# Axial attention: row maxima taken from the stacked scores instead of from scores by query

### What does this kernel compute?

```python
xg = group_norm(x, G=32)                        # statistics over all rows
xn = layer_norm(xg) * ln_g + ln_b               # per token, 128 channels
q, k, v = split_heads(xn @ Wq, xn @ Wkv)        # 8 heads of 32; q scaled by 32**-0.5
attn = softmax(einsum('bhid,bhjd->bhij', q, k)) # 128 x 128 for each row and head
out = einsum('bhij,bhjd->bhid', attn, v)
out = (out * sigmoid(xn @ Wg + bg)) @ Wo + bo
return x + out
```

### What does the change do?

The scores by query are gone. The stacked scores are computed first (`raw_scores`), VectorE takes their maximum over keys with a reduction that turns 32 x 32 blocks, and what is left (four groups of partitions) is turned by TensorE and combined by VectorE (`combine_max`), which also writes the shift's operand. The shift is added to the scores last; then sums and products with `v` of the pair before follow. The sums go to 4 rows of each quarter of the partitions, so the first turn has 128 columns instead of 512; the inverses go to SBUF instead of PSUM. Rows 0 to 7 have no stacks: their scores are the sum of four products of 32 partitions for each block (`strips`), and their DMAs are left out. The output is added and stored half a step later.

```diff
-WARM_UPS = (2, 6, 4, 4)
-FIRST_GN = 5
+WARM_UPS = (2, 6, 4)
+FIRST_GN = 2
+STRIP_STEPS = 2
...
 find_max(pair, n):
-    nc.vector.reduce_max(row_max[:, quads, 0:PAIR * HG], score_ps[:, quads], AX.X).then_inc(max_sb, 1)
+    nc.vector.tensor_reduce(row_max[:, quads, 0:SUM_BLOCKS],
+                            score_ps[:, quads].rearrange("p r k (c t) -> p r (k c) t", c=SUB),
+                            AX.X, ALU.max, apply_transpose=True).then_inc(max_sb, 1)
+def combine_max(pair):
+    dve.wait_ge(max_ps, pair + 1)
+    nc.vector.reduce_max(max_cols[:], turned_max.rearrange("p (n l) -> p l n", n=SUB), AX.X)...
+    nc.vector.tensor_tensor(neg_max[:]..., max_cols[:]..., sub_mask[:]..., ALU.mult).then_inc(negmax_sb, 1)
...
+def raw_scores(it, b, half):
+    ...
+    for n, quads in enumerate(HALVES):
+        ...
+            pe.wait_ge(probs_sb, 2 * pair - 1 + n)
+        done = (strips if uses_strips(it) else stacks)(b, half, range(QUADS)[quads])
+        done.then_inc(raw_score_ps, 1)
+def strips(b, half, heads):
+    for k in range(HEAD_ROWS):
+        for n, (qp, kp) in enumerate(zip(Q_PARTS, K_PARTS)):
+            for r in heads:
+                done = nc.tensor.matmul(score_ps[:, r, k], qk_part[dims, b, kp, g, tok],
+                                        qk_part[dims, b, qp, g, tok], start=k == 0 and n == 0, ...)
...
 sum_probs:
-    for r in range(QUADS):
-        done = nc.tensor.matmul(sum_ps[q].rearrange("p g t -> p (g t)"), twos[:],
-                                probs[:, pb, r].rearrange("p k t -> p (k t)"), start=True, stop=True)
+    for k in range(HEAD_ROWS):
+        for r in range(QUADS):
+            done = nc.tensor.matmul(to[q, :], sum_cols[:, k], probs[:, pb, r, k], start=k == 0,
+                                    stop=k == HEAD_ROWS - 1)
...
 TensorE, step(it, b):
-    scores_by_query(it, b, 0, 0); project_out(2 * it - 2, 0); scores_by_query(it, b, 0, 1)
-    sum_probs(it - 1, 1, 1); transpose_x(it + 2, b); project_v(1 - b, 0)
-    transpose_max(2 * it); attend(it - 1, 1 - b, 1, 1); project_v(1 - b, 1)
-    scores(it, b, 0); project_gates(1 - b, 0..1)
-    scores_by_query(it, b, 1, 0); project_out(2 * it - 1, 1); scores_by_query(it, b, 1, 1)
-    sum_probs(it, 0, 0); project_qk_part(it + 2, b, 0, 0); transpose_max(2 * it + 1)
-    attend(it, b, 0, 0); project_qk_part(it + 2, b, 0, 1); scores(it, b, 1); project_qk(it + 2, b, 1)
+    raw_scores(it, b, 0); project_out(2 * it - 3, 1); transpose_x(it + 2, b)
+    project_v(b, 0, work_b); project_v(b, 1, work_a); transpose_max(2 * it); project_gates(b, 0..1)
+    shift(2 * it); sum_probs(it - 1, 1, 1); attend(it - 1, 1 - b, 1, 1)
+    raw_scores(it, b, 1); project_out(2 * it - 2, 0); project_qk_part(it + 2, b, 0, 0..1)
+    transpose_max(2 * it + 1); project_qk(it + 2, b, 1)
+    shift(2 * it + 1); sum_probs(it, 0, 0); attend(it, b, 0, 0)
...
 ScalarE, step(it, b), second pair:
-    take_qk(it + 2, 0, 0); take_max(2 * it + 1); upper_part(it + 2, b, 0, 0); take_qk(it + 2, 0, 1)
-    softmax_exp(2 * it + 1, 1, 0..1); take_qk(it + 2, 1, 0..1)
+    xt_upper(it + 2, b); take_gates(it, b, 1)
+    take_qk(it + 2, 0, 0); take_qk(it + 2, 0, 1); upper_part(it + 2, b, 0, 0); upper_part(it + 2, b, 0, 1)
+    take_qk(it + 2, 1, 0); upper_part(it + 2, b, 1, 0)
+    softmax_exp(2 * it + 1, 1, 0..1); take_qk(it + 2, 1, 1)
...
 VectorE, step(it, b), second pair:
-    find_max(2 * it + 1, 0); add_residual(it - 1, 1, 1); find_max(2 * it + 1, 1); invert(2 * it)
-    gate(it, b, 0, 0)
+    invert(2 * it - 1); find_max(2 * it + 1, 0..1); add_residual(it - 1, 0, 0)
+    gate_attention(it - 1, 1 - b, 1); combine_max(2 * it + 1); divide_by_sums(2 * it - 1, 1)
...
 VectorE and GpSimd, start:
+first_lower_parts(0); find_max(0, 0..1); ...; first_lower_parts(1)       # VectorE, lower parts of steps 0 and 1
+group_norm(2, 0); layer_norm(2, 0); group_norm(3, 1)                     # GpSimd, were VectorE's
-pool_stacks(0, 0); lower_part(1, 1, 0..1, 0..1); pool_stacks(1, 1)       # GpSimd
```

More of the change, by code:

```diff
@@ L233, in has_fourth, with from_step @@
             return not is_int(it) or it < STEPS - 4
-        def has_prev(it):
-            return not is_int(it) or it > 0
+        def from_step(it, first):
+            return not is_int(it) or it >= first
         def xt_bank(it):
@@ L286, in store @@
                 sp.dma_start(out_rows[:, bass.ds(PAIR * pair, PAIR), :], y_sb[:, buf]).then_inc(y_stored[buf], 16)
[L288 to L293, removed]
-            def step(it, b):
-                if has_prev(it):
+            def step(it, b):
+                if from_step(it, STRIP_STEPS - 1) and has_next(it):
+                    copy_stacks(it + 1, 1 - b)
+                if from_step(it, 2):
+                    store(2 * it - 3, 1)
+                if from_step(it, 1):
                     store(2 * it - 2, 0)
-                    if has_next(it):
-                        copy_stacks(it + 1, 1 - b)
-                    store(2 * it - 1, 1)
             steps_of(sp, step)
-            for pair in (2 * STEPS - 2, 2 * STEPS - 1):
+            for pair in (2 * STEPS - 3, 2 * STEPS - 2, 2 * STEPS - 1):
                 store(pair, pair % 2)
@@ L475, in take_v @@
             def take_v(it, b, half):
+                banks = (work_a, work_b) if is_int(it) and it == 0 else (work_b, work_a)
                 act.wait_ge(v_ps, 2 * it + half + 1)
@@ L523, in _, with first_step @@
-            act.wait_ge(wscale, 9)
-            def step(it, b):
[L526 to L530, removed]
+                    first_upper_part(0, g, j)
+            take_xt(1)
+            take_v(0, 0, 0)
+            take_v(0, 0, 1)
+            xt_upper(1, 1)
+            act.wait_ge(wscale, 9)
+            def first_step():
+                for half in range(2):
+                    softmax_exp(0, 0, half)
+                for g in range(HG):
+                    for j in range(2):
+                        first_upper_part(1, g, j)
+                for g in range(HG):
+                    take_gates(0, 0, g)
+                take_xt(2)
+                for half in range(2):
+                    softmax_exp(1, 1, half)
+                xt_upper(2, 0)
+                take_qk(2, 0, 0)
+                take_qk(2, 0, 1)
+                upper_part(2, 0, 0, 0)
+                upper_part(2, 0, 0, 1)
+                take_qk(2, 1, 0)
+                upper_part(2, 0, 1, 0)
+                take_qk(2, 1, 1)
@@ L531, in step @@
+            def step(it, b):
+                if is_int(it) and it == 0:
+                    return first_step()
+                second = has_second(it)
+                if has_next(it):
+                    upper_part(it + 1, 1 - b, 1, 1)
                 if second:
                     take_xt(it + 2)
[L533 to L539, removed]
@@ L540, in step @@
-                if late:
-                    upper_part(it + 1, 1 - b, 1, 1)
+                for half in range(2):
+                    take_v(it, b, half)
+                take_gates(it, b, 0)
+                if not second:
+                    take_gates(it, b, 1)
                 for half in range(2):
                     softmax_exp(2 * it, 0, half)
-                if nxt:
-                    take_gates(it + 1, 1 - b, 0)
                 if second:
                     xt_upper(it + 2, b)
-                if nxt:
-                    take_gates(it + 1, 1 - b, 1)
@@ L551, in step @@
[L551 removed]
+                    take_gates(it, b, 1)
                     take_qk(it + 2, 0, 0)
[L553 to L554 removed]
+                    take_qk(it + 2, 0, 1)
                     upper_part(it + 2, b, 0, 0)
[L556 removed]
+                    upper_part(it + 2, b, 0, 1)
+                    take_qk(it + 2, 1, 0)
+                    upper_part(it + 2, b, 1, 0)
                 for half in range(2):
@@ L559, in step @@
                 if second:
-                    for j in range(2):
-                        take_qk(it + 2, 1, j)
+                    take_qk(it + 2, 1, 1)
             steps_of(act, step)
@@ L695, in gate_attention @@
-            def gate_attention(it, b, half):
+                nc.vector.reciprocal(inv_t[:], sum_t[:, :, 0:HEAD_ROWS].rearrange("p c k -> p k c")).then_inc(
+                    sums_inverted, 1)
+                dve.wait_ge(sums_inverted, pair + 1)
+                nc.vector.transpose(inv_sb[:].rearrange("p g t -> p (g t)"),
+                                    inv_t[:].rearrange("p k (c a) -> p (k c) a", a=1).to_broadcast(
+                                        [P, SUM_BLOCKS, DIM_HEAD])).then_inc(inverses_back, 1)
@@ L766, in _, with first_lower_parts @@
             scale_of_exp()
-            for n in range(2 * HG):
-                g, j = divmod(n, 2)
-                dve.wait_ge(qk_hi, n + 1)
-                nc.vector.tensor_tensor(qk_part[:, 0, 2 * j + 1, g], first_qk_banks[n], qk_part[:, 0, 2 * j, g],
-                                        ALU.subtract).then_inc(first_lo, 1)
-            first_group_norm(2)
```

(214 more changed lines are left out.)

246 lines of the change are left out of this document (115 added, 131 removed).

### What did one profiled run look like?

The page is one execution under the profiler, slowest core; times in us unless marked ns, Lnnn a source line. Parts: engine busy times, 40 slices in busy tenths (PEclk is TensorE's granted clock), DMA queues, the critical chain, the costliest instruction groups (busy, mean ns, idle before and its releaser), DMA issues.

```text
span 325.1 us, 9807 instructions
## 1 busy us (share of the span) xinstructions
PE 298.9 (92%) x3754; PEld 212.6 (65%) x3754; DVE 242.7 (75%) x474; ACT 199.3 (61%) x324; POOL 196.7 (61%) x186
## 2 busy tenths in 40 slices
PE   2667888999999999999999999999999999999873
PEld 1556656576767676776667676767676767666552
DVE  2498977696878878786869686869687786666874
ACT  0102568676767677776768676767676777765340
POOL 7004589778694949495868586776859473444000
PEclk9997999999999999999999999999999999999999
DMA  5950086617474666657483829292938475665701
GB/s 171 293 141 0 3 218 153 149 31 177 104 177 119 149 143 144 146 122 169 97 182 87 199 65 205 63 204 63 203 85 181 111 163 131 140 155 117 178 18 32
DMA packets 36582, 42.99 MB, mean 132 GB/s; under 512 B 5392, under 2 KB 22416, under 8 KB 36560
## 3 DMA queue, kind: packets, MB, share of 16 engines
q1 hardware_dynamic: 34672, 40.65, 54.4%
q0 software_dynamic: 480, 1.31, 1.5%
q10 hardware_dynamic: 1408, 0.72, 0.8%
HBM read 4.92 MB, written 4.19 MB: 28 GB/s over the span
## 4 chain that ended last, share of the span: by engine, by line
PE 78%; DVE 8%; POOL 6%; DMA 3%; issue 3%; ACT 1%; SPq 0%; DVEq 0%; POOLq 0%
PE work_a L876 14%; PE work_b L876 13%; PE attn_ps L977 10%; PE attn_ps L986 9%; PE score_ps L948 9%; PE sum_ps L960 9%; PE score_ps L924 6%; DMA x_sb<-in_x 3%; PE score_ps L940 3%; PE work_a L863 2%; DVE ch_stats L635 2%; POOL stack L268 2%; POOL qk_part L385 1%; POOL ln_rstd L360 1%; PE score_ps L835 1%
## 5 line engine op out<-in xcount | busy, mean ns | idle before, releaser
L385 POOL TENSOR_TENSOR qk_part<-qk,qk_part 128x512 f16<-128x512 f32 x60 | 69.7, 1163 | 70.4 <-ACT qk_part L465 70.4
L686 DVE TENSOR_REDUCE row_max<-score_ps 128x8 bf16<-128x1024 f32 x64 | 77.9, 1219 | 40.5 <-PE score_ps L924 40.5
L489 ACT ACTIVATE probs<-score_ps,exp_scale 128x1024 f32<-128x1024 f32 x64 | 67.9, 1113 | 9.2 <-PE score_ps L948 9.2
L465 ACT CAST qk_part<-qk 128x512 f16<-128x512 f32 x60 | 37.7, 633 | 0.0
L986 PE MATMUL attn_ps<-wo_sb,og 128*128 128x128 f32 x240 | 34.7, 288 | 0.0
L977 PE MATMUL attn_ps<-probs,v_sb 128*32 128x128 f32 x1024 | 34.6, 276 | 0.0
L948 PE MATMUL score_ps<-stack 128*128 128x128 f16 x512 | 34.2, 220 | 0.0
L700 DVE SCALAR_TENSOR_TENSOR gated<-gate_t,attn_ps 128x512 f32<-128x512 f32 x32 | 22.0, 688 | 16.2 <-PE attn_ps L977 15.0
L960 PE MATMUL sum_ps<-probs,twos 128*32 128x512 f32 x256 | 34.1, 605 | 0.0
L461 ACT COPY qk<-work_b 128x512 f32<-128x512 f32 x30 | 17.6, 586 | 25.4 <-PE work_b L876 25.4
L986 PEld LDWEIGHTS attn_ps<-wo_sb,og 128*128 128x128 f32 x240 | 29.0, 191 | 3.1
(11 more groups left out here) (145 smaller groups left out, 621.5 us busy)
## 6 DMA issues: line engine op xcount, KB each, us to landing
stack<-qk_part SPq DMA_DIRECT2D x246, 128.0 KB, 2.4
out<-y_sb SPq DMA_DIRECT2D x32, 128.0 KB, 1.9
x_sb<-in_x SPq DMA_DIRECT2D x7, 512.0 KB, 8.4
stack<-qk_part POOLq DMA_DIRECT2D x10, 128.0 KB, 3.7
x_sb<-in_x SPq DMA_DIRECT2D x2, 256.0 KB, 5.9
w_sb<-in_L_conv_Wkv ACTq DMA_DIRECT2D x1, 256.0 KB, 7.6
w_sb<-in_L_conv_Wq ACTq DMA_DIRECT2D x1, 128.0 KB, 6.5
w_sb<-in_L_conv_Wg ACTq DMA_DIRECT2D x1, 128.0 KB, 7.1
```

The costliest lines, as they stand in the source:

```text
L385: nc.gpsimd.tensor_tensor(qk_part[:, b, 2 * j + 1, g], qk[:, g, j], qk_part[:, b, 2 * j, g], ALU.subtract).then_inc(qk_lo, 1)
L465: nc.scalar.copy(qk_part[:, b, 2 * j, g], qk[:, g, j]).then_inc(qk_hi, 1)
L489: nc.scalar.activation(probs[:, pb, HALVES[half]], score_ps[:, HALVES[half]], ACT.Exp, scale=exp_scale[:, 1:2]).then_inc(probs_sb, 1)
L686: nc.vector.reduce_max(row_max[:, quads, 0:PAIR * HG], score_ps[:, quads], AX.X).then_inc(max_sb, 1)
```

### What were the times without the change?

| quantity | value |
|---|---|
| time, median of 3 (lowest, highest) | 328.26 us (326.8, 329.18) |
| profiled execution: own time / span | 326.83 / 325.1 us |
| TensorE matmul busy | 298.9 us (92%) |
| TensorE weight load busy | 212.6 us (65%) |
| VectorE busy | 242.7 us (75%) |
| ScalarE busy | 199.3 us (61%) |
| GpSimd busy | 196.7 us (61%) |
| chain that ended last | TensorE 78%, VectorE 8%, GpSimd 6%, DMA 3% |
| mean granted TensorE clock, share of full speed | 0.993 |

### What happened to the run time?

Change in run time: -2.5%.

The kernel after takes 320.18 us (median of 4, 317.87 to 322.68), the kernel before beside it 327.53 us. The ratio is 0.9749, 95% interval 0.9704 to 0.9794: faster by 2.5%. The traces are compared inside the loop, where the clock is 1.00.

The account below looks back on a forecast made before the run. The prediction took the kernel to be bound by TensorE's work. Its terms summed to 328 - 21 + 4 - 2 + 1 + 8 = 318 us, leaned slightly lower to 316 us, range 308 to 326.

Parts of the forecast that it names:

- TensorE bounds the loop before: Steady loop of the kernel before: TensorE busy 65.00 of 65 us, its work alone the chain, 17.2 us for four rows.
- The scores by query cost 21 us on TensorE's chain: Loop: removing them saves 0.66 us for each of 32 pairs of rows, 21 us, all on TensorE's chain.
- VectorE's load of some 13.5 us a step stays below TensorE's: Loop: VectorE's load of some 13.5 us a step stays under the 15.9 us that TensorE keeps.
- ScalarE's copies and casts ahead of the second pair's exponentials hold TensorE by 0.4 us a step: Loop: three copies and three casts queued ahead; the second exponential holds TensorE some 0.4 us a step, 6 us in all.
- Strips for rows 0 to 7 cost 4 us: First four pairs: 64 strips take about 2.64 us against 0.66 + 1.00 before, an estimate of +4 us.
- Start 2 us less, end 1 us more: Start: stack transfers and the last warm-up gone give back about 2 us; the end loses about 1 us.
- Turned maxima cost what plain ones do: VectorE's maximum with a turn inside takes the plain one's time, 1.22 us twice.
- a doubled maximum: Slower case: the turned maximum takes twice the plain one, VectorE 18.4 us a step, kernel near 345 us; slower overall 0.10.
- the 8 us held back for waits: Waits in the new order: 6 us for ScalarE's queue holding TensorE plus 2 us of small waits.
- small waits: Small waits in the first pair: another 2 us.

### Why the prediction held, and which of its steps failed

The prediction was 316 us, 308 to 326, faster; measured were 320.18 us against 327.53. The direction was right and the range held, but that the sum came out so near is in part luck: the waits were given to the wrong engine, and errors in other terms cancelled.

**The main cause.** Taking the scores by query out of TensorE's order shortens its own step from 17.2 to about 15.8 us (15.81 us in a kernel in which VectorE's two waits were removed and ScalarE's exponentials put first, so that TensorE is busy for 63.70 of 65 us). The kernel after takes 16.57 us a step, because two of VectorE's instructions now read both operands from SBUF and wait for GpSimd's: the division by the sums takes 1.65 instead of 0.69 us in the loop, the new making of the shift's operand 1.32 instead of 0.29 us in every second pair. With one operand of the division put in PSUM again the step fell to 15.93 us and the kernel to 312.76 us; with one of the shift's operand alone, to 16.30 us and 317.01 us. So 0.64 of the 0.76 us a step that were lost come back with the division's operand alone. The two gains do not add up: with both operands in PSUM the step was 15.92 us, and only putting ScalarE's exponentials first as well took the last 0.11 us.

The Trainium skill, "SBUF — State Buffer", section "Who interferes with whom", has a rule for this: a VectorE instruction with two SBUF inputs contends with a GpSimd instruction that reads SBUF, the one that starts first keeps the shared port for its whole length, and the other blocks. The traces agree in both directions: VectorE's division went from 0.69 to 1.65 us behind GpSimd's, and GpSimd's subtraction from 1.16 to 1.68 us behind VectorE's. That holds for GpSimd's instructions on 128 x 512 elements. In the kernel before, a VectorE addition with both operands in SBUF took its usual 0.69 us at 45.76 us, in the middle of a GpSimd instruction of 1.40 us on 128 x 4 elements that had started at 45.22: there the whole length did not count.

Point by point:

- *TensorE bounds the loop before:* right: it is busy for all of the 65 us. It agrees that the kernel before did not change (327.69 us) when the same division read both operands from SBUF and GpSimd's subtractions were stretched to 1.396 us.
- *The scores by query cost 21 us on TensorE's chain:* the size was right, 1.3 us a step forecast and about 1.4 us shown as TensorE's own gain (17.2 to 15.81). Only 0.65 us a step (17.22 to 16.57) arrived.
- *VectorE's load of some 13.5 us a step stays below TensorE's:* this step failed. The load was 62.36 of 65 us, 15.9 us a step. The count of work was right, as both operands put in PSUM show (53.66 of 65 us, 13.1 us a step); that the division kept its 0.68 us when its operand moved from PSUM to SBUF was the error. The prediction saw the inverses move and priced the instruction by the row of the old operands. The trace of the kernel before already held the price, in its chain of waits at the start:

```profile
28.12 0.70 DVE xg L741
...
33.62 1.65 DVE xg L741
```

Both are the same addition on 128 x 512 elements with a GpSimd instruction of that size under way (since 27.83 and 33.07 us). The first has one operand in PSUM, the second has both in SBUF.

- *ScalarE's copies and casts ahead of the second pair's exponentials hold TensorE by 0.4 us a step:* failed for this kernel. With ScalarE's exponentials put ahead of the third copy and cast it took 320.63 us and 16.67 us a step, no less. The wait exists, behind VectorE's: with VectorE's two waits removed the same reordering took the step from 15.92 to 15.81 us.
- *Strips for rows 0 to 7 cost 4 us:* mis-sized. 64 strips (products of 32 partitions) take 1.69 us on the chain, not 2.64; against the 0.66 + 1.00 us that they replace that is nothing. The kernel after shows it here, in the chain:

```profile
61.19 1.69 PE score_ps L961 x64
```

- *Start 2 us less, end 1 us more:* 2.96 less and 1.97 more by the starts of the steps (0.54 more in step 1). Most of the loss at the end is the clock, which the prediction did not name. After 4 us (285 to 289) in which TensorE was busy for 1.9, its granted clock fell to 0.50, the lower of its two levels (1.2 GHz), from 290 to 293 us, and three groups of products took 4.52 us there (sums, products with `v`, scores; 289.27 to 293.79) that take 2.88 us at full clock in a step of the loop. In the kernel before the clock is 1.00 from 280 to 320 us.
- *Turned maxima cost what plain ones do:* right, 1.220 us against 1.219. The way to the slower side that was named, a doubled maximum, did not happen.

So the 8 us held back for waits were nearly what the loop lost (0.76 us over twelve steps, 9 us), but that is luck: the prediction put 6 of them on ScalarE and 2 on small waits, and they were VectorE waiting for GpSimd. The 4 us for the strips, which did not come, were an error to the other side.

### What carries over to other kernels?

When a change moves an operand of a VectorE instruction from PSUM to SBUF, price the instruction anew: with both operands in SBUF it can wait out a GpSimd instruction that started just before. Look up in the timelines which of the two starts first, and whether the one that will wait has slack; in the kernel before the same move cost nothing, as the division mostly started first and GpSimd, which had slack, did the waiting; in the kernel after, where VectorE waits and had become the chain, it cost 2%. After removing work from the bounding engine, add up the other engines' new durations before taking the old engine's saving as the gain.

### What did the runs show of the hardware?

- Where a VectorE instruction with two operands in SBUF and a GpSimd instruction on 128 x 512 elements met, the later one lost nearly the rest of the earlier one. A `neg_max` of 0.29 us took 1.32 us behind a GpSimd instruction that started 0.12 us ahead of it and lasted 1.29 us, and 1.09 us where that one had started 0.35 us ahead (the kernel with the division's operand in PSUM). GpSimd's subtraction of 1.16 us took 1.68 us behind a division of 0.68 us that started 0.02 us ahead. Each time the loss is some 0.14 us less than the rest.
- VectorE's maximum over 128 x 1024 scores takes 1.220 us with 32 x 32 blocks turned inside it and 1.219 us without.
- 64 products of 32 partitions (128 x 128, float16) took 1.69 us, 16 of 128 partitions took 1.00 us: four times the instructions for 1.7 times the time.
